# Four bias transfers of the last 512 tokens: issued in the seventh attention group, or after the last

## The diff under test

The four transfers move behind the loop over the steps and behind the last four output transfers; GpSimd first waits until the output transfers of tiles 30 and 31 have landed. The last output transfers wait for the earlier bias transfers (`d_bias`) in place of these four (`d_bias2`). The loads of the second feed-forward stage's last two chunks, which read tiles 28 to 31, wait for `d_bias2`.

```diff
@@ sync_prep and sync_resid, f == 1
                 Y.wait_ge(d_add[t2], 2 * c + t2)
...
+                if c >= NC - 2:
+                    Y.wait_ge(d_bias2, 4 * NA - 1)
@@ add_out
                 G.wait_ge(s_out, (c, u))
-                if c < NA - 1:
-                    G.wait_ge(d_bias, 4 * NA - 5)
-                else:
-                    G.wait_ge(d_bias2, 4 * NA - 1)
+                G.wait_ge(d_bias, 4 * NA - 5)
@@ the loop over the attention's steps
             for unit in units.get(s, ()):
                 add_out(*unit[:2])
-            if (c, dc) == (NA - 2, 2):
-                for t4 in range(4):
-                    G.wait_ge(d_xt[t4], NA - 1)
-                    bias_add(4 * NA - 4 + t4, d_bias2)
         for u in range(8):
             add_out(NA - 1, u)
+        for i in range(2):
+            G.wait_ge(d_add[i], 4 * NA - 2 + i)
+        for ti in range(4 * NA - 4, 4 * NA):
+            bias_add(ti, d_bias2)
```

## The computation

```python
x = x + 0.5 * ffn(layernorm(x))      # ternary weights, 8-bit activations
x = x + attn(layernorm(x))
x = x + 0.5 * ffn(layernorm(x))

def attn(x):
    K = exp(x @ Wk1 + bk1)
    O_ar = cumsum(K * x) / (cumsum(K) + 1e-6) * sigmoid(x @ Wq1 + bq1)
    ...
    return (O_ar + O_ma) @ Wproj + bproj      # bproj: the bias of this change
```

## Baseline

| | us |
|---|---|
| time, median of 3 runs (lowest to highest) | 3421.05 (3420.5 to 3455.82) |
| profiled execution, its own time | 3425.52 |
| span of the slowest core, 6, in it | 3424.5 |
| spans of cores 0, 2, 4, 7 | 3418.3, 3419.6, 3419.2, 3420.6 |
| spans of cores 1, 3, 5 | 3407.4, 3405.9, 3403.6 |
| TensorE busy on core 6 | 3197.9 (93%) |
| VectorE, ScalarE, GpSimd busy on core 6 | 2546.3, 1782.6, 697.5 |

### Its profile

The page is one execution under the profiler, slowest core; times in us unless marked ns, Lnnn a source line. Parts: engine busy times, 40 slices in busy tenths (PEclk is TensorE's granted clock), DMA queues, the critical chain, the costliest instruction groups (busy, mean ns, idle before and its releaser), DMA issues.

```text
span 3424.5 us, 62642 instructions; the slowest of 8 cores (3403.6 to 3424.5 us)
## 1 busy us (share of the span) xinstructions
PE 3197.9 (93%) x23254; PEld 2268.8 (66%) x23254; DVE 2546.3 (74%) x4625; ACT 1782.6 (52%) x2495; POOL 697.5 (20%) x1382
## 2 busy tenths in 40 slices
PE   1667999999999999998999988999999999999999
PEld 1545777777777777764444436777777777777775
DVE  4865777777777766657999986777777777777775
ACT  7773444444444444446899964444444444444442
POOL 0000000000000000002444531333333333333331
PEclk9988999999999999999999999999999999999999
DMA  9776622222222222183234455244444444444443
GB/s 305 246 223 176 165 69 69 67 68 67 68 68 69 68 62 63 50 147 92 47 60 87 67 94 142 69 130 124 135 133 127 129 125 127 128 125 139 129 128 133
DMA packets 120409, 386.80 MB, mean 113 GB/s; under 512 B 14896, under 2 KB 37424, under 8 KB 111408
## 3 DMA queue, kind: packets, MB, share of 16 engines
q1 hardware_dynamic: 102576, 340.84, 32.0%
q0 software_dynamic: 17536, 41.95, 9.5%
HBM read 306.20 MB, written 101.71 MB: 119 GB/s over the span
## 4 chain that ended last, share of the span: by engine, by line
PE 76%; DVE 11%; ACT 4%; issue 4%; DMA 4%; SPq 1%; POOL 1%; DVEq 0%; POOLq 0%; ACTq 0%
PE ps L854 22%; PE ps L840 22%; PE ps L875 13%; PE ps L909 10%; PE ps L1018 5%; PE ps L1037 2%; DVE hring L1318 1%; DMA stg<-wgt 1%; DMA half<-wdt 1%; DMA x1s<-out 1%; PE ps L924 1%; SPq L526 1%; DVE tq L1361 1%; DVE pp L1292 1%; DVE kk L1589 1%
## 5 line engine op out<-in xcount | busy, mean ns | idle before, releaser
L840 PE MATMUL ps<-aq,wg 128*128 128x256 bf16 x7936 | 955.0, 274 | 21.8 <-DVE pp L1292 11.9
L854 PE MATMUL ps<-aq,wu 128*128 128x256 bf16 x7936 | 948.8, 273 | 15.0 <-DVE hring L1318 15.0
L840 PEld LDWEIGHTS ps<-aq,wg 128*128 128x128 fp8e4 x7936 | 776.8, 98 | 191.4 <-issue 33.6
L854 PEld LDWEIGHTS ps<-aq,wu 128*128 128x128 fp8e4 x7936 | 775.8, 98 | 110.4 <-issue 20.1
L1788 ACT ACTIVATE pp<-pp 128x512 f32<-128x512 f32 x496 | 311.3, 628 | 896.9 <-DVE pp L1292 896.7
L1292 DVE TENSOR_TENSOR pp<-ps,cgb 128x512 f32<-128x512 f32 x496 | 339.6, 685 | 429.6 <-PE ps L840 428.0
L875 PE MATMUL ps<-wd,hring 128*128 128x512 fp8e4 x2048 | 480.1, 382 | 22.0 <-ACT wd L1697 11.4
L1318 DVE TENSOR_TENSOR hring<-ps,pp 128x512 f32<-128x512 f32 x496 | 340.1, 686 | 152.3 <-PE ps L854 99.1
L1797 ACT ACTIVATE pp<-hring 128x512 f32<-128x512 f32 x496 | 312.4, 630 | 265.7 <-DVE hring L1318 265.7
L909 PE MATMUL ps<-wdf,hring 128*128 128x512 fp8e4 x1680 | 402.4, 380 | 0.0
L1793 ACT CAST hring<-tq 128x512 bf16<-128x512 int32 x512 | 310.5, 618 | 159.0 <-DVE tq L1361 157.7
(11 more groups left out here) (164 smaller groups left out, 3155.2 us busy)
## 6 DMA issues: line engine op xcount, KB each, us to landing
wdf<-wdf SPq DMA_DIRECT2D x120, 512.0 KB, 3.8
wdf<-wdf SPq DMA_DIRECT2D x120, 384.0 KB, 3.4
stg<-wut SPq DMA_DIRECT2D x21, 1024.0 KB, 8.2
stg<-wgt SPq DMA_DIRECT2D x16, 1024.0 KB, 29.4
stg<-wdt SPq DMA_DIRECT2D x16, 1024.0 KB, 14.5
xr<-x SPq DMA_DIRECT2D x32, 512.0 KB, 4.9
x1s<-xr SPq DMA_DIRECT2D x32, 512.0 KB, 2.6
x1s<-bpr POOLq DMA_DIRECT2D x32, 512.0 KB, 7.9
```

Source lines behind the costliest of these rows:

```text
L840: mm = te.matmul(out=ps[:, k, t2 * CT:(t2 + 1) * CT], lhsT=cols(WG, ic, i0), rhs=aq[c % 2][:, ic, :], start=(ic == 0), stop=(ic == 7))
L854: mm = te.matmul(out=ps[:, 2 + k, t2 * CT:(t2 + 1) * CT], lhsT=cols(WU, ic, i0), rhs=aq[c % 2][:, ic, :], start=(ic == 0), stop=(ic == 7))
```

## Expected

In the attention stage four engines hand steps on, so ScalarE's wait stops all; core 6 gains 14.8 + 2 us, from 3424.5 to about 3408. Some 16 us off the slowest core became 15 off the median: 3406 us, range 3399 to 3414.

## Timing with the edit

New time over old: 0.9969, so close to no change.

| | before | after |
|---|---|---|
| time, median of 20 runs, us | 3420.89 | 3410.18 |
| ratio, 95% interval | | 0.9969 [0.9957, 0.9981] |
| profiled execution, its own time, us | 3425.52 | 3410.1 |
| span of the slowest core (6), us | 3424.5 | 3409.0 |
| spans of all cores, us | 3403.6 to 3424.5 | 3403.5 to 3409.0 |

The kernel is 0.31% faster, 10.7 us by the medians (3420.89 - 3410.18). Executions in which the cores of a die ran at a lower granted clock are left out of the ratio but not of the medians; without everything above 3450 us the medians are about 3419 and 3410 us, some 9 us apart.

A forecast was written before the change was run, and what follows sets the result against it.

The forecast's parts named there:

- ScalarE's wait for its output buffer goes in full: Attention stage, behind the four bias transfers: ScalarE's idle wait vanishes, 14.8 us on core 6, 10.5 on core 7, 2.0 on core 5.
- The four issues that leave GpSimd's step count as nothing: Attention stage, GpSimd: four transfer issues leave its step, counted as no gain.
- TensorE loses its clock in the pause, which gives 2 us more: Attention stage, eight projection matmuls after the pause: 3.57 us against 1.73, so some 2 us more come back.
- From the slowest core of one profile to the median: 16 us off the slowest span, 15 off the median: Whole kernel: the slowest core falls some 16 us in the profile, taken as 15 us off the median, 3406 us.
- The new place costs 0 to 2 us: Second feed-forward stage: the four transfers run beside its loads, nobody waits for over a millisecond, added cost 0 to 2 us.
- The other side, first loads of the second stage held up, 3433 us: Second feed-forward stage: the 2 MB bias burst delays its first loads some 27 us, giving 3433 us; no separate chance given.

## Afterwards

### Why the prediction was right in direction, and too large in size

The main cause: with the four bias transfers in the seventh attention group, the output transfer issued next on the same queue landed 19 to 32 us after its issue instead of 5 to 6, and ScalarE, which may not write its output buffer again before that, stood still for 2.0 to 14.8 us and stopped TensorE, VectorE and GpSimd with it. Moving them took that wait away: the attention stage, which had taken 491.2 us on one core and up to 503.8 on another, takes 489.5 or 489.6 us on all eight. With the transfers left in the old place and four output buffers in place of two, the stage also took 489.8 to 490.0 us on seven cores (491.2 on the eighth) and the kernel 3414.2 us, against 3425.6 to 3426.3 us before on that chip, so the wait for the buffer alone is the loss. With eight transfers there instead of four the wait grew to 24.4 to 39.4 us and the kernel took 3455.1 us.

- *ScalarE's wait for its output buffer goes in full* (14.8, 10.5 and 2.0 us on cores 6, 7 and 5): right. The attention stage shortened by 14.3, 10.4 and 1.6 us on these three.
- *The four issues that leave GpSimd's step count as nothing*: right. From one subtraction to the next, across the step with the four issues, core 6 took 7.77 us (1953.58 to 1961.35), and the same step without them 7.78 us in the kernel after (1951.71 to 1959.49).
- *TensorE loses its clock in the pause, which gives 2 us more*: wrong, this is the term that failed in the sum. The first eight projection matmuls behind the pause did take 3.57 us, where eight before it stand on the chain with 1.73 (1.89 in TensorE's own timeline), but ScalarE's next copies came at their usual pace. Its output copies in the kernel before, core 6, in order of time (start, length, and the idle time before it):

```profile
1966.66 0.59 ACT L1877 COPY out<-ps 128x512 f32<-128x512 f32 x1
...
1974.41 0.59 ACT L1877 COPY out<-ps 128x512 f32<-128x512 f32 x1
...
1997.13 0.58 ACT L1877 COPY out<-ps 128x512 f32<-128x512 f32 x1 [14.81 <-DMA x1s<-out]
...
2004.03 0.58 ACT L1877 COPY out<-ps 128x512 f32<-128x512 f32 x1
...
2011.20 0.58 ACT L1877 COPY out<-ps 128x512 f32<-128x512 f32 x1
```

  From 1997.13 to 2004.03 is 6.90 us, no more than the 7.17 of the next step. The attention stage was longer by the wait and by nothing beside it on core 6 (503.8 - 489.5 = 14.3, wait 14.8), so the low clock had cost nothing there.

  Elsewhere in the same stage it does cost. Once near its end TensorE idles for some 2.3 us, waiting for VectorE, and the eight projection matmuls behind that take 1.89 to 3.46 us on 40 of the 48 cores of the six profiles, but 3.57 on the other eight. Kernel before, core 0, then core 4:

```profile
2053.00 1.89 PE L1037 MATMUL ps<-wub,ob 128*128 128x512 bf16 x8 [2.27 <-DVE cgb L1161]
...
2052.70 3.57 PE L1037 MATMUL ps<-wub,ob 128*128 128x512 bf16 x8 [2.27 <-DVE cgb L1161]
```

  On those eight (core 4 here, three cores with the transfers left out) the stage is 1.1 to 1.5 us longer than 489.5 us (489.8 with four buffers) and the wait together; on the 40 it agrees with that sum to 0.5 us. So this is what core 4 lost beside its wait. Why the same 3.57 us cost nothing behind the pause and over 1 us there, no run here shows.

- *From the slowest core of one profile to the median: 16 us off the slowest span, 15 off the median*: too large. The time follows the core whose start and wait together end last, and the starts differ by core: 1569.2 to 1578.5 us in that profile. Core 2 started last, with a wait of 8.9 us. Had every core of that execution taken 489.5 us, core 2 would have ended the stage at 1578.5 + 489.5 = 2068.0 us, where core 6 did at 1576.4 + 503.8 = 2080.2: 12.2 us less, not 16. The forecast worked out cores 5, 6 and 7 alone. That the slowest span after, 3409.0 us, lies near the forecast 3408 is in part luck: the latest start in that profile is 1574.4 us, against 1578.5 before. Besides, the profiled execution took 3425.5 us where the median was 3421, and the medians fell by 10.7 us.
- *The new place costs 0 to 2 us*: right. The second stage took 1296.1 to 1297.5 us by core before and 1297.1 to 1297.3 after; with the four transfers left out altogether it took 1297.0 to 1297.1 on the five cores with the shortest attention stage, and the kernel had the ratio 0.9966 [0.995, 0.9981], against 0.9969 [0.9957, 0.9981] for the move.
- *The other side, first loads of the second stage held up, 3433 us*: the loads were held up, the loss did not come. The burst took up to 32.2 us there too, and the two loads of `x1s` issued beside it took a median of 16.0 us to land on core 6, against 3.4 in the kernel before. But nothing in that stretch waited for a transfer except GpSimd itself, ahead of the four issues (9.6 to 12.9 us), with nothing else to do until the second chunk.

### What to carry to other kernels

Transfers delay one another even where they touch different data, and here not on the burst's own queue alone: before a burst is issued, look at who waits for the transfers behind it, and how many buffers lie between. Two cures gave the same attention stage to within half a microsecond on seven of eight cores, moving the burst to where nobody waits and giving the waiting engine more buffers. A wait on one core's profile is not yet a gain in the kernel's time: work out for every core when it starts, what it waits and when it ends, with the wait and without, and compare the last ones. A low clock behind a pause is not a price by itself: the same 3.57 us for eight matmuls cost nothing at one place of this stage and 1.1 to 1.5 us at another.

### What was not expected of the hardware

The queue behaved as if in order. On all eight cores of the kernel before, the output transfer landed 2.6 to 4.1 us after the last bias transfer (core 6: bias 1957.9 + 35.4 = 1993.3, output 1965.1 + 32.0 = 1997.1). The Trainium skill, DMA: Bandwidth & Descriptors, section "Two DMAs through the same engine are not ordered", says that within one queue of one DMA engine descriptors start in order, but that an earlier one need not have finished writing when a later one completes; these landings agree with the start in order, and no run here shows the rest.

The burst held up another queue as well. Two loads of 512 KB that SyncE issues from its own queue while the last bias transfer and the output transfer are in flight, core 6, kernel before, then the same two in the kernel after:

```profile
L682 SPq DMA_DIRECT2D xp<-x1s x2: 319/1554/2789, 1983.4 to 1983.8; - x2
...
DMA to landing us min/median/max: 13.6/15.2/16.8
...
L684 SPq DMA_DIRECT2D xp<-x1s x2: 320/353/386, 1981.5 to 1982.0; - x2
...
DMA to landing us min/median/max: 4.1/4.6/5.1
```

On the other cores they took 6.4 to 14.3 us before and 3.2 to 6.1 after. How much of the output transfer's 32 us is the order of its own queue, and how much is what all queues share, no run here separates.

The length of the burst differs by core, 23.9 to 35.4 us for the slowest transfer, and with it the wait, 2.0 to 14.8 us. Of cores 0 and 1, 2 and 3, 4 and 5, 6 and 7, the one that issued later waited longer in both profiles of the kernel before (11.8 against 2.8, 8.9 against 2.2, 10.9 against 2.0, 14.8 against 10.5; then 10.7 against 3.0, 14.1 against 4.5, 11.4 against 2.7), but for one couple of the second: core 2 issued 5.5 us after core 3, and had no wait against 2.3. With four buffers the slowest bias transfer took longer on the later core of all four couples (30.4 to 35.4 us against 23.5 to 27.6); with eight transfers the later core waited longer in three of four. The Trainium skill, HBM Reference, section "Specifications (TRN2)", says that pairs of cores share a domain's bandwidth. Whether that is the cause, no run here shows; it stays open.
